# Head attention: the scores of both heads ahead of the first two context parts of a step

## The edit

In each step before, TensorE issued the scores of head 0, the two first context parts, and the scores of head 1; in the first step of a pair the second context part came behind the scores of head 1. Now it issues the scores of head 0, the scores of head 1, and then the two first context parts, in all steps alike. Everything behind them in the step, every wait and every matmul stays as it was.

```diff
             for g in range(LAST + 1):
                 pi, j = g // T, g % T
                 pj = pi < NPAIRS - 1 if j < 6 else pi > 0
-                last_read = j == 0 and pi > 0
                 if pj:
                     halves = halves + 1
                 if g < LAST - 1:
-                    scores(pe, g + 2, 0)
+                    for h in range(2):
+                        scores(pe, g + 2, h)
                 context_low(pe, g)
-                if not last_read:
-                    context_high(pe, g)
-                if g < LAST - 1:
-                    scores(pe, g + 2, 1)
-                if last_read:
-                    context_high(pe, g)
+                context_high(pe, g)
                 if pj:
                     pj_wait(pe, pi, j)
                 if g in CHUNK:
```

## What the kernel has to compute

```python
def _L0_attn_b_ref(x, q_w, q_b, k_w, k_b, v_w, v_b, l_w, l_b):
    q = jnp.einsum('bsd,hpd->bhsp', x, q_w) + q_b
    k = jnp.einsum('bsd,hpd->bhsp', x, k_w) + k_b
    v = jnp.einsum('bsd,hpd->bhsp', x, v_w) + v_b
    scores = jnp.einsum('bhqp,bhkp->bhqk', q, k) / jnp.sqrt(jnp.float32(P))
    attn = jax.nn.softmax(scores, axis=2)
    ctx = jnp.einsum('bhqk,bhkp->bqhp', attn, v)
    concat = ctx.reshape(ctx.shape[0], ctx.shape[1], H * P)
    return concat @ l_w.T + l_b

x = x + attn_a(layernorm(x))
x = x + ffn(layernorm(x))
x = x + attn_b(layernorm(x))
x = x + ffn(layernorm(x))
```

## The kernel as it stood

| | |
|---|---|
| time, median of 3 runs | 1487.13 us (1485.92 to 1489.75) |
| the profiled execution | 1487.11 us, span 1485.3 us |
| granted TensorE clock, mean | 0.993 |
| PE, matmul | 1437.5 us busy, 97% of the span |
| PEld, weight load | 1023.3 us, 69% |
| DVE, VectorE | 1067.1 us, 72% |
| ACT, ScalarE | 919.1 us, 62% |
| POOL, GpSimd | 280.6 us, 19% |
| chain that ended last, PE | 88%: scores (L1134) 29%, context parts (L1147) 28% |

### Profiler output for the unedited kernel

The page is one execution under the profiler, slowest core; times in us unless marked ns, Lnnn a source line. Parts: engine busy times, 40 slices in busy tenths (PEclk is TensorE's granted clock), DMA queues, the critical chain, the costliest instruction groups (busy, mean ns, idle before and its releaser), DMA issues.

```text
span 1485.3 us, 43343 instructions
## 1 busy us (share of the span) xinstructions
PE 1437.5 (97%) x18426; PEld 1023.3 (69%) x18426; DVE 1067.1 (72%) x2172; ACT 919.1 (62%) x1727; POOL 280.6 (19%) x325
## 2 busy tenths in 40 slices
PE   7999889999999999999999999999999999999996
PEld 6988874566677675667777756677777565677486
DVE  6885037888666678886766788876666887787754
ACT  5764566656666666566666666666666666666552
POOL 4165623013210012130000120400001214000055
PEclk9999999999999999999999999999999999999999
DMA  8501221001110011010000110110101101101002
GB/s 222 197 19 45 77 65 39 22 23 46 30 29 16 16 42 32 23 48 16 17 16 16 41 33 21 34 34 17 30 16 40 32 23 34 34 16 30 1 19 58
DMA packets 44464, 58.30 MB, mean 39 GB/s; under 512 B 8231, under 2 KB 32656, under 8 KB 44144
## 3 DMA queue, kind: packets, MB, share of 16 engines
q1 hardware_dynamic: 35120, 38.27, 9.4%
q0 software_dynamic: 9152, 17.26, 4.3%
HBM read 22.14 MB, written 19.32 MB: 28 GB/s over the span
## 4 chain that ended last, share of the span: by engine, by line
PE 88%; DVE 6%; ACT 3%; issue 2%; another core or an unknown queue 1%; DMA 0%; DVEq 0%; ACTq 0%
PE bank L1134 29%; PE bank L1147 28%; PE bank L1057 6%; PE bank L1062 4%; PE bank L1071 4%; PE bank L406 3%; PE bank L434 3%; PE bank L1289 2%; PE bank L1285 2%; DVE nmx L1169 1%; PE bank L1246 1%; DVE stats L1330 1%; ACT hT L528 1%; PE bank L811 1%
## 5 line engine op out<-in xcount | busy, mean ns | idle before, releaser
L1178 ACT ACTIVATE prob<-bank,nmx 128x1024 f32<-128x1024 f32 x512 | 570.2, 1114 | 419.8 <-DVE nmx L1169 409.4
L1169 DVE TENSOR_REDUCE nmx<-bank 128x1 f32<-128x1024 f32 x512 | 626.1, 1223 | 201.7 <-PE bank L1134 183.8
L1147 PE MATMUL bank<-prob,vsc 64*64 64x512 f32 x4096 | 644.5, 590 | 1.7 <-DVE ctxT L1196 1.0
L1134 PE MATMUL bank<-q,k 64*64 64x512 f32 x2048 | 527.4, 591 | 3.0 <-ACT prob L1178 1.9
L1134 PE MATMUL bank<-q,ks 64*64 64x512 f32 x2048 | 526.0, 590 | 0.0
L1147 PEld LDWEIGHTS bank<-prob,vsc 64*64 64x64 f32 x4096 | 237.3, 133 | 119.1 <-issue 46.7
L1057 PE MATMUL bank<-xT,wqkv_sb 64*64 64x256 f32 (+1 forms) x1560 | 211.6, 434 | 0.0
L1134 PEld LDWEIGHTS bank<-q,ks 64*64 64x64 f32 x2048 | 139.0, 133 | 75.8 <-issue 21.0
L1741 POOL DMA_INDIRECT yg<-yslots,row_ring x64 | 65.1, 1017 | 608.6 <-PE bank L1134 579.6
L1134 PEld LDWEIGHTS bank<-q,k 64*64 64x64 f32 x2048 | 135.1, 133 | 37.5 <-issue 8.3
L1057 PEld LDWEIGHTS bank<-xT,wqkv_sb 64*64 64x64 f32 x1560 | 92.2, 133 | 86.7 <-issue 36.5
(11 more groups left out here) (270 smaller groups left out, 1623.8 us busy)
## 6 DMA issues: line engine op xcount, KB each, us to landing
ks<-k SPq DMA_DIRECT2D x62, 256.0 KB
yslots<-slots_sb SPq DMA_DIRECT2D x7, 640.0 KB, 3.6
slots_sb<-xslots SPq DMA_DIRECT2D x5, 640.0 KB, 4.7
xslots<-xhat_r POOLq DMA_DIRECT2D x5, 512.0 KB, 7.1
yslots<-xhat_r POOLq DMA_DIRECT2D x5, 512.0 KB, 12.3
w_sb<-in_w SPq DMA_DIRECT2D x1, 2048.0 KB, 9.7
wqkv_sb<-in_wqkv SPq DMA_DIRECT2D x1, 2048.0 KB, 18.9
xslots<-xhat_r,row_s POOLq DMA_INDIRECT x112
```

The costliest lines, as they stand in the source:

```text
L1134: ins = nc.tensor.matmul(bank[rows(c), SC[h][n], :], kk[r, cols(2 * j + c, HD)], qst[pi % 2][r, cols(n, HALF)], start=True, stop=True)
L1147: ins = nc.tensor.matmul(bank[rows(h), CX[n], :], vsc[s][rows(r), rows(h)], prob[g % 3][h][rows(r), cols(n, HALF)], start=(j == 0 and firs ...
L1169: nc.vector.tensor_reduce(nmx[:, 2 * s + h:2 * s + h + 1], bank[:, SC[h][0]:SC[h][0] + 2, :], mybir.AxisListType.XY, ALU.max, negate=True) ...
L1178: nc.scalar.activation(prob[g % 3][h][:].rearrange("p (n c) -> p n c", c=HALF), bank[:, SC[h][0]:SC[h][0] + 2, :], ACT.Exp, bias=nmx[:, 2 ...
```

## On the chip

The kernel now needs 2.0% more time.

The changed kernel takes 1515.85 us (median of 8 runs, 1514.90 to 1519.83) against 1487.02 us before: 28.8 us more, a ratio of 1.0198 with a 95% interval of 1.0184 to 1.0213. The profiled execution has a span of 1511.3 us; the granted TensorE clock is 0.994, as before.

What follows compares the result with a forecast made beforehand. The prediction took TensorE, busy 219.63 of 220 us, as the bound: waits of 0.09 to 0.15 us in 144 steps add 13 to 22 us to 1487 us, forecasting 1503 us, range 1490 to 1520 us.

Steps and rivals of the forecast that it cites:

- The predicted wait for the exponential: Head attention: head 1's scores, moved forward, wait for the previous step's exponential of head 1 to finish reading their banks; 13 to 22 us.
- TensorE has no slack, so the change can only add waits: Head attention: TensorE is busy 219.63 of 220 us; no matmul is added or removed, and almost no waits exist to remove.
- Head 1's scores come 0.86 us behind head 0's, and the exponential of the step before then isn't done: Head attention step: scores would stand at 1258.82, but the banks they write free only at 1258.99; 0.7 us slack becomes 0.17 lack.
- The lack: Head 1's scores in a step: 0.17 us short, about 0.3 us if the weight load no longer hides; two steps share it.
- head 1's row maximum not coming much earlier: VectorE takes heads one after the other, having just finished head 0 and value scaling when head 1's maximum starts at 1256.47.
- A small lack in each of the 144 steps without a chunk of the mixture of experts or of a layer norm, 13 to 22 us in all: Of 256 steps, the 144 not long enough to hide the lack each lose 0.09 to 0.15 us: 13 to 22 us.
- Steps with a chunk are long enough to hide it: Of 256 steps, 112 carry chunks and are long enough to hide the wait for head 1's exponential.
- A pair's first step brings nothing: First step of a pair of heads: its changed order brings no gain, as TensorE is full there too.
- The final context parts lose some cover: Final context parts lose head 1's scores as cover behind the first context parts, which may add a little; no size given.

## Review

### Why the prediction was right in direction and range, and wrong on the main cause

**The main cause.** The changed kernel is slower by 28.8 us mainly because GpSimd's indirect DMAs, the gathers and scatters of the mixture of experts, moved within the step (the work on one tile of 128 keys for one pair of heads). The second half of a step's projection work waits for TensorE's semaphore post that the first half is done. In 104 of the 256 steps such a DMA is released by the scores of head 1, which the change brought 0.86 us forward, and so GpSimd now issues it about when that post falls due. The post then comes up to 1.57 us late, and the second half waits for it. With GpSimd's release alone moved, and the order of TensorE's work as before, the kernel took 1511.44 us, 24.4 us more than before. With the new order kept and only the release put back it took 1496.69 us instead of 1515.85.

The two effects, 24.4 and 9.6 us, add up to more than the 28.8 us, and the runs don't show why. In the traces the surplus lies in steps with an indirect DMA, and there the wait for the exponential shrank: where nothing holds them, head 1's scores start 0.86 us behind head 0's, and what they start later than that comes to 2.4 us over the 104 steps with an indirect DMA in the changed kernel, and to 7.1 us with the release put back.

**The forecast.** Slower, at 1503 us in a range of 1490 to 1520, was the right way and held 1515.85. The predicted wait for the exponential exists, and alone it makes the kernel 9.6 us slower. But all of the predicted 16 us were put down to it, and GpSimd wasn't in the argument at all. That the range held the other 19.2 us too is luck.

- *TensorE has no slack, so the change can only add waits.* Right for nearly all steps: in a stretch of the last batch it was busy for 219.63 of 220 us before, and idle for 3.05 us over the same steps after. Where it was wrong, see the first step of a pair.
- *Head 1's scores come 0.86 us behind head 0's, and the exponential of the step before then isn't done.* The place was right: in one step of the changed kernel they start at 1275.30 and 1276.18. The lack was mis-sized, at 0.17 to 0.3 us. It rested on head 1's row maximum not coming much earlier. In fact it came 0.17 us earlier: VectorE starts it 2.65 us behind the step's first score matmul after the change, 2.82 before. The old start had been held by the end of head 1's scores too (the last row of them at 1255.83, 0.59 us long, and the maximum at 1256.47), not by VectorE's order alone. In a step without a DMA the timeline after shows what is left of the lack:

```profile
1337.72 0.59 PE L1134 MATMUL bank<-q,k 64*64 64x512 f32 x2
...
1340.37 1.22 DVE L1169 TENSOR_REDUCE nmx<-bank 128x1 f32<-128x1024 f32 x1
...
1342.06 0.60 PE L1134 MATMUL bank<-q,k 64*64 64x512 f32 x2
...
1342.63 0.19 ACT L1178 ACTIVATION_READ_ACCUMULATOR prob<-bank,nmx 128x1 f32 x1
...
1342.88 0.14 PEld L1134 LDWEIGHTS bank<-q,ks 64*64 64x64 f32 x2 [0.66 <-ACT prob L1178]
1342.93 0.61 PE L1134 MATMUL bank<-q,k 64*64 64x512 f32 x2
```

  The weight load comes 0.25 us behind the exponential's accumulator read, as predicted, but the read starts 4.91 us behind the first score matmul of its step, not 5.09. The scores of head 1 start at 1342.93, 0.87 us behind head 0's: almost nothing is lost here.
- *A small lack in each of the 144 steps without a chunk of the mixture of experts or of a layer norm, 13 to 22 us in all.* With GpSimd's release put back the term measured 9.6 us, and 8.2 us in the steps of that trace. That is a net figure: a pair's first steps gave 5.0 us back, and the others lost 13.2. Nor is the lack in each step: in that trace head 1's scores start more than 0.09 us late in 44 of 253 steps. When head 1's row maximum was halved as well, 7.2 of the 8.2 us went; that edit gained in the old order too, about 8 us. And the steps were the wrong ones: 26.1 us of the whole loss lie in 52 steps with an indirect DMA, in the last half of a pair of heads.
- *Steps with a chunk are long enough to hide it.* Right for the exponential, within 1.6 us over the 112 of them in the trace with the release put back. Wrong for the post: the 22 chunk steps among these 52 lost 10.2 us, and the six that carry a layer norm went from 4.85 to 5.70 us.
- *A pair's first step brings nothing.* It brought 6.9 us back, over the 22 such steps without a chunk (the first pair, which had the common order, left out): 4.63 us before, 4.32 after. Head 1's scores stood between the two first context parts there. Halving head 1's maximum in the old order gave 5.4 us back in the same steps, which points to a wait for the exponential; how much of the 6.9 us that is was not tested.
- *The final context parts lose some cover.* Neither shown nor excluded. With the short maximum and GpSimd's old place, both orders differ by 1.0 us in the steps, but the first steps of a pair hold 2.1 us in favour of the new order. In the others it is 3.1 us longer, and what of that is lost cover was not tested.

**What stays open.** The runs don't show why GpSimd's issue makes the post late. That the post is late isn't the same as that the matmul is: in one step of the changed kernel an indirect DMA starts at 1278.51, and the first half's post, due at the modelled end of 1278.55, arrives at 1280.01. The final context parts behind it started on time (1278.37), and their post came at 1280.10, only 0.09 us behind the first half's, although their last matmul has a modelled end of 1279.41. That looks like posts held up together, but it is argued, not shown. Nor is each post held: in the same step the posts of the two first context parts, due at 1278.10 and 1278.11 during the row of the DMA before (1277.23 to 1278.20), came at 1278.12 and 1278.18. Also open is why the last four steps of a pair, with 16 short matmuls in a half instead of 8, are hit so much harder: of the posts due during an indirect DMA's row 48 of 49 were late there, and 8 of 51 in the first four.

### What to carry to other kernels

Before an instruction is moved, list everything that waits on its semaphore, on all engines: a wait that is there only for pacing moves as well, and what it paces may collide with something new. A slack of a few tenths of a microsecond is read as a chain through every engine of the loop, and each start in it is checked for all that can hold it, as moving one link moves others. Where a change has a side effect through another engine, cross the two by an edit that moves that engine alone.

### What the runs showed of the hardware

A semaphore post of TensorE that fell due during the row of a GpSimd indirect DMA was up to 1.57 us late. It was so for 56 of 100 such posts of one kind in the changed kernel, by more than 0.3 us; the other 44 came within 0.2 us of the modelled end. In the step of the changed kernel where a post due at 1278.55 came at 1280.01, ScalarE's exponential and VectorE's maximum in the same stretch posted on time (1278.94 and 1279.18). The lateness lasted beyond GpSimd's row: the row goes from 1278.51 to 1279.48, and the post came at 1280.01, in the slice in which the DMA queues show their next traffic. The throughput line for 1275 to 1281 us, in 40 slices of 0.15 us, has bursts that begin in the slices at 1275.75, 1278.75 and 1279.95:

```profile
GB/s 0 0 0 0 0 410 28 0 0 0 0 0 0 0 0 0 0 0 0 0 0 0 0 0 0 223 49 0 0 0 0 0 0 86 43 0 0 0 0 0
```

The Trainium skill, "Perfetto Trace Analysis", section "DMA Instruction — SWDGE (GPSIMD)", says that such a row ends when the last descriptors have been generated, not when the data has moved. This trace agrees: the slice of the last burst begins 0.47 us behind the row's end.
